# Neighbour rows on SyncE's queue into three buffers, and bulk transfers on ScalarE's queue

## The edit

SyncE loads rows for 13 steps (88, 142, ... 736) in place of 11, into three buffers in turn, each with a semaphore of its own, up to three steps ahead. The reload of x (eight transfers) is issued by ScalarE, ahead of its histograms. The zeros of the sums are issued by ScalarE in eight pieces, at steps 140, 210, ... 630.

```diff
-    BY_SP = [k for k in range(P // 2, GS) if k % (P // 2) == P // 4]
+    BY_SP = list(range(88, 740, 54))
+    SPARES = 3
...
-        spare = growf[:, FREE + ROWB * P:FREE + ROWB * P + D]
+        spare = [growf[:, FREE + ROWB * P + i * D:FREE + ROWB * P + (i + 1) * D] for i in range(SPARES)]
...
+        PIECES = 8
+        zero_steps = {140 + 70 * i: i for i in range(PIECES)}
...
             sp.wait_ge(s_x1d, 16 * LOADS)
-            for c in range(LOADS):
-                n0, n1 = c * LN, min((c + 1) * LN, NT - 1)
-                sp.dma_start(xa[:, n0:n1, :], x[n0 * P:n1 * P, :].rearrange("(n p) d -> p n d", p=P)).then_inc(s_xr, 16)
-            sp.dma_start(xa[0:LAST, NT - 1, :], x[(NT - 1) * P:N, :]).then_inc(s_xr, 16)
-
             sp.wait_ge(s_idx, 1)
             at = [sp.alloc_register(f"row{i}") for i in range(HS)]
             for j, k in enumerate(BY_SP):
-                if j:
-                    sp.wait_ge(s_step, BY_SP[j - 1] + 1)
+                if j >= SPARES:
+                    sp.wait_ge(s_step, BY_SP[j - SPARES] + 1)
...
-                        sp.dma_start(spare[e0 + i:e0 + i + 1, :], x1_d[bass.ds(node, 1), :]).then_inc(s_sprow, 16)
-
-            sp.dma_start(sums_d[0:E2, :].rearrange("(p t) w -> p (t w)", p=P).rearrange("p (q z) -> p q z", z=P),
-                         every(zero[:, 0:P], RUN * W // P)).then_inc(s_adz, 16)
+                        sp.dma_start(spare[j % SPARES][e0 + i:e0 + i + 1, :], x1_d[bass.ds(node, 1), :]).then_inc(s_sprow[j % SPARES], 16)
...
+            act.wait_ge(s_x1d, 16 * LOADS)
+            for c in range(LOADS):
+                n0, n1 = c * LN, min((c + 1) * LN, NT - 1)
+                act.dma_start(xa[:, n0:n1, :], x[n0 * P:n1 * P, :].rearrange("(n p) d -> p n d", p=P)).then_inc(s_xr, 16)
+            act.dma_start(xa[0:LAST, NT - 1, :], x[(NT - 1) * P:N, :]).then_inc(s_xr, 16)
+
             def histogram(h):
...
+            def zero_sums(i):
+
+                q = RUN * W // P // PIECES
+                act.dma_start(sums_d[0:E2, :].rearrange("(p t) w -> p (t w)", p=P).rearrange("p (q z) -> p q z", z=P)[:, i * q:(i + 1) * q, :],
+                              every(zero[:, 0:P], q)).then_inc(s_adz, 16)
+
             blocks = {ready(b) + ACT_BLOCK: b for b in woven}
             for k in range(GS):
+                if k in zero_steps:
+                    zero_sums(zero_steps[k])
```

More of the change, by code:

```diff
@@ L190, in gnn_moe @@
     COUNTED = step_hist(HB - 1) + 8
+    assert all(k % P for k in BY_SP)
     assert COUNTED + 8 < GS and step_up(PB) < GS
@@ L349, in gnn_moe @@
         wins = growf[0:1, FREE:FREE + ROWB * P].bitcast(i32)
-        spare = growf[:, FREE + ROWB * P:FREE + ROWB * P + D]
-        assert FREE + ROWB * P + D <= GR * HT * W
+        spare = [growf[:, FREE + ROWB * P + i * D:FREE + ROWB * P + (i + 1) * D] for i in range(SPARES)]
+        assert FREE + ROWB * P + SPARES * D <= GR * HT * W
         def row_indices(p):
@@ L494, in gnn_moe @@
         s_row = [sem(f"s_row{g}") for g in range(RB)]
-        s_sprow, s_gidx, s_gsp = sem("s_sprow"), sem("s_gidx"), sem("s_gsp")
+        s_sprow = [sem(f"s_sprow{i}") for i in range(SPARES)]
+        s_gidx, s_gsp = sem("s_gidx"), sem("s_gsp")
         s_zero, s_adz = sem("s_zero"), sem("s_adz")
@@ L746, in _ @@
             pool.iota(icol, pattern=[[1, RUN]], base=0, channel_multiplier=0).then_inc(s_icol, 1)
-            pool.wait_ge(s_adz, 16 * 3)
+            pool.wait_ge(s_adz, 16 * (2 + PIECES))
             pool.wait_ge(s_seidx, 1)
@@ L979, in _ @@
                 experts(i)
-            act.wait_ge(s_adz, 16 * 3)
+            act.wait_ge(s_adz, 16 * (2 + PIECES))
             for i in range(LAG, LAG + 2):
@@ L1094, in _ @@
             v(dve.tensor_copy(edf, edi))
-            for p in sorted({k % P for k in BY_SP}):
-                v.mark(dve.tensor_copy(row_indices(p), esf[p:p + 1, :, :].rearrange("p c e -> p (c e)")))
+            v.mark(dve.tensor_copy(growf[:, FREE:FREE + ROWB * P].bitcast(u32), esf.rearrange("p c e -> p (c e)")))
             v.wait()
@@ L1778, in _ @@
                 if k in BY_SP:
-                    pe.wait_ge(s_sprow, 16 * P * (BY_SP.index(k) + 1))
-                    given = spare
+                    j = BY_SP.index(k)
+                    pe.wait_ge(s_sprow[j % SPARES], 16 * P * (j // SPARES + 1))
+                    given = spare[j % SPARES]
                 else:
```

## The program it belongs to

```python
# N = 6250 nodes, D = 256
h = layernorm(x)
support = h @ make_octonion_mul(gnn_weight)
msgs = edge_weight[:, None] * support[src]
out = segment_sum(msgs, dst)                     # dst is sorted
x = x + tanh(batchnorm(out) * gamma + beta)

f = layernorm(x)
g = (f @ W_gat).reshape(M, HEADS, NUM_EXPERTS)   # 4 heads, 4 experts
e = leaky_relu(a_src[src2] + a_dst[dst2])        # src2, dst2: edge_index and self loops
alpha = softmax of e over the edges of one dst2
scores = layernorm(segment_sum(g[src2] * alpha) + b_gat).mean(heads)
x = x + sum over the top 2 experts of weight * (gelu(f @ W1 + b1) @ W2 + b2)
```

## The kernel as it stood

| what | value |
|---|---|
| median time | 2274.07 us |
| the profiled execution's own time | 2278.52 us |
| its span in the profile | 2276.7 us |
| GpSimd busy | 1601.1 us, 70% |
| TensorE busy (matmul) | 1858.7 us, 82% |
| ScalarE busy | 1050.7 us, 46% |
| VectorE busy | 1031.1 us, 45% |
| chain that ended last | GpSimd 53%, issue 19%, TensorE 13%, DMA 7% |

### Its profile

The page is one execution under the profiler, slowest core; times in us unless marked ns, Lnnn a source line. Parts: engine busy times, 40 slices in busy tenths (PEclk is TensorE's granted clock), DMA queues, the critical chain, the costliest instruction groups (busy, mean ns, idle before and its releaser), DMA issues.

```text
span 2276.7 us, 42238 instructions
## 1 busy us (share of the span) xinstructions
PE 1858.7 (82%) x8979; PEld 1546.0 (68%) x8979; DVE 1031.1 (45%) x3863; ACT 1050.7 (46%) x3307; POOL 1601.1 (70%) x1659
## 2 busy tenths in 40 slices
PE   1688888888889777777799999999999999981048
PEld 1678778777888767767757777777777777660037
DVE  7766665566565666664800132231322222131347
ACT  6765666667666766304162333333333333330036
POOL 0777777777777777774577777777777777777370
PEclk7555555665655565555569999999999999995569
DMA  8933333333333333392622122221222222227376
GB/s 271 254 105 104 104 105 107 106 102 105 106 104 106 105 105 104 105 302 84 201 45 48 36 54 43 54 61 43 54 44 53 61 43 54 43 55 245 94 239 210
DMA packets 176660, 242.75 MB, mean 107 GB/s; under 512 B 48554, under 2 KB 133481, under 8 KB 176308
## 3 DMA queue, kind: packets, MB, share of 16 engines
q0 software_dynamic: 64912, 111.38, 20.3%
q1 hardware_dynamic: 99860, 90.86, 12.8%
q10 hardware_dynamic: 11664, 38.28, 4.3%
HBM read 166.83 MB, written 73.54 MB: 106 GB/s over the span
## 4 chain that ended last, share of the span: by engine, by line
POOL 53%; issue 19%; PE 13%; DMA 7%; ACT 3%; DVE 3%; SPq 2%; POOLq 0%; DVEq 0%; ACTq 0%
POOL grow L767 32%; POOL regC L741 19%; PE bank L1790 6%; DMA regC<-x_d,regE 4%; PE bank L1885 2%; PE bank L1727 2%; DMA srt_d<-srt 2%; POOL adst_d L752 2%; SPq L610 2%; ACT regA L802 1%; ACT ol L819 1%; ACT ohf L820 1%; PE bank L1883 1%; PE bank L1695 1%; PE bank L1754 1%
## 5 line engine op out<-in xcount | busy, mean ns | idle before, releaser
L741 POOL DMA_INDIRECT regC<-x_d,regE x771 | 757.2, 982 | 285.1 <-issue 219.1
L767 POOL DMA_INDIRECT grow<-node_d,srt x771 | 741.8, 962 | 235.1 <-issue 234.7
L1790 PE MATMUL bank<-regC 128*128 128x64 f32 x3084 | 661.5, 392 | 153.6 <-DMA regC<-x_d,regE 131.9
L1790 PEld LDWEIGHTS bank<-regC 128*128 128x128 f32 x3084 | 623.1, 301 | 185.7 <-DMA regC<-x_d,regE 154.0
L819 ACT ACTIVATE ol<-iof,sint 128x128 bf16<-128x128 f32 x1024 | 400.4, 391 | 48.2 <-PE bank L1695 48.1
L933 ACT ACTIVATE ol<-bank,b1s 128x256 f32<-128x256 f32 (+1 forms) x400 | 175.9, 472 | 488.4 <-PE bank L1848 457.0
L1847 PE MATMUL bank<-regC,ol 128*128 128x256 f32 x1568 | 385.1, 389 | 15.2 <-ACT ol L933 15.2
L1328 DVE TENSOR_TENSOR regB<-regB,bank 128x128 f32 x782 | 224.9, 288 | 369.5 <-PE bank L1790 347.1
L1837 PE MATMUL bank<-regB,regC 128*128 (+2 forms) x1600 | 377.0, 387 | 11.5 <-ACT ol L933 11.0
L1837 PEld LDWEIGHTS bank<-regB,regC 128*128 128x128 f32 x1600 | 293.8, 192 | 88.1 <-issue 33.7
L1847 PEld LDWEIGHTS bank<-regC,ol 128*128 128x128 f32 x1568 | 290.1, 191 | 90.6 <-issue 54.0
(11 more groups left out here) (343 smaller groups left out, 1549.6 us busy)
## 6 DMA issues: line engine op xcount, KB each, us to landing
grow<-node_d SPq DMA_DIRECT2D x1664, 0.1 KB
y_d<-regA ACTq DMA_DIRECT2D x49, 512.0 KB
grow<-x_d SPq DMA_DIRECT2D x1408, 1.0 KB
x_d<-regA SPq DMA_DIRECT2D x14, 896.0 KB, 4.1
regC<-x_d,regE POOLq DMA_INDIRECT x771, 3.3
grow<-node_d,srt POOLq DMA_INDIRECT x771, 2.4
sums_d<-zero SPq DMA_DIRECT2D x1, 12288.0 KB
sums_d<-regA ACTq DMA_DIRECT2D x32, 384.0 KB, 2.4
```

The lines of the kernel that those rows point to most:

```text
L741: pool.indirect_dma_start(rows[:, i % RS, :], None, x1_d, bass.IndirectOffsetOnAxis(ap=step_src[:, k:k + 1], axis=0)).then_inc(landing(i)[ ...
L767: pool.indirect_dma_start(gslot(h)[:, t, :], None, node_d, bass.IndirectOffsetOnAxis(ap=srcu[:, h * HT + t:h * HT + t + 1], axis=0)).then_ ...
L1790: ins = pe.matmul(slot(k)[:, m * WN:(m + 1) * WN], given[:, m * P:(m + 1) * P], onehot[:, k % OS, :], start=True, stop=True)
```

## Measured

Run time stayed within half a per cent, up by 0.2%.

The changed kernel takes 2279.03 us (median of 19 runs, 2275.54 to 2284.70), the kernel before 2275.82 us (19 runs, 2272.76 to 2277.32): a ratio of 1.002, 95% interval 1.0013 to 1.0027. The change makes the kernel slower by 3.2 us (0.2%: little, but the interval leaves out 1), where the prediction had 2266 us and faster.

What follows compares the result with a forecast made beforehand. The prediction took GpSimd's issue of 771 gathers to bound the graph layer, then a chain of waits through the sorted words. 2274.1 - 15.9 (gains) + 8 (stall) = about 2266 us, range 2256 to 2275 us.

Steps and rivals of the forecast that it cites:

- the stall of the reload: GpSimd in the graph layer, from about 90 us, waiting for TensorE's first histogram at step 15: some 8 us lost.
- on an empty queue: ScalarE's issue of the reload of x ahead of its first histogram: 15 to 20 us, histogram ending near 97 us.
- the unlikely way to 2279 us: Reload issue on ScalarE takes the full 28 us, stall about 18 us; slower by over 0.2% had chance 0.11.
- pieces of the zeros delaying GpSimd: Graph layer: a few pieces delay GpSimd too, added to the 18 us stall to reach 2279 us; no separate size.
- VectorE's wait of 13.3 us: After the graph layer, VectorE's wait for the sorted words, held behind the zeros: the whole 13.3 us goes, no more.
- some 30 us: After the graph layer: with the zeros on another queue, the sorted words come back some 30 us sooner.
- Two gathers fewer: GpSimd in the graph layer: two gathers fewer save 2 x 1.28 = 2.6 us.
- the three buffers: SyncE's deeper prefetch of rows in the graph layer: frees nothing, as no wait shows TensorE held by SyncE rows.
- the 15.9 us of the forecast: Sum of the predicted gains: 13.3 us of VectorE's wait for the words and 2.6 us of gathers.

## Looking back

### Why the prediction was wrong: the stall of the reload was sized at 8 us and was 19

**The main cause.** The change has a gain and a loss of about equal size, and the loss is a little larger. The loss: ScalarE issues the reload of x ahead of its first histogram, is held by this for 28.4 us, TensorE waits 21.3 us for the histogram, and GpSimd, which sets the pace of the graph layer, stands still for 19.0 us. The gain: without the zeros ahead of it the store of the sorted words is no longer held, worth 15.9 us when the zeros alone were moved. With the reload put back on SyncE and all else as changed, the kernel took 2260.5 us against the changed kernel's 2279.0 us; with the reload alone moved to ScalarE it took 2291.2 us against 2275.9 us before.

**The step that failed.** The prediction said that the reload would take 15 to 20 us to issue "on an empty queue", that the first histogram would end near 97 us, and that GpSimd would stand still for some 8 us from about 90 us. The path was right, and the stall began where it said, after the gather that ended at 88.7 us. The term that was mis-sized is the issue: it took 28.4 us, so that the histogram only began at 97.2 us, and GpSimd went on at 107.7 us. The 8 to 13 us that were missing in the issue are the 11 us that were missing in the stall. ScalarE's queue was empty; the DMA engines were not. The windows of the trace of the changed kernel (from and to, length, busy us and instructions of TensorE, its weight loads, VectorE, ScalarE and GpSimd, granted clock, DMA share, GB/s) show them full all through the issue, a share of 1 or a little more:

```profile
68.00:72.00 4.00, 0.66 (x4) 0.47 (x3) 1.73 (x7) 1.70 (x14) 2.98 (x3) 0.50 1.20 138
72.00:82.00 10.00, 7.28 (x34) 7.28 (x35) 5.99 (x22) 0.00 (x0) 7.45 (x8) 0.50 1.04 340
82.00:95.00 13.00, 2.37 (x12) 2.18 (x11) 3.33 (x12) 0.00 (x0) 5.15 (x6) 0.50 1.08 346
95.00:100.00 5.00, 0.00 (x0) 0.00 (x0) 0.00 (x0) 2.82 (x11) 0.00 (x0) 0.50 0.96 306
100.00:110.00 10.00, 4.36 (x33) 4.35 (x34) 1.46 (x6) 10.00 (x40) 1.89 (x2) 0.50 0.10 33
```

The trace of the kernel before has them full in the same stretch (1.06 from 72 to 82 us, 1.09 from 82 to 95 us). Issued from SyncE, ahead of the neighbour rows, with all else as changed, the same eight transfers took 27.9 us. So an empty queue did not shorten the issue, and the 28.4 us that the kernel before already showed on SyncE (26.31 us for seven transfers, 2.11 us for the last) was the figure to take over unshortened. Full DMA engines alone do not hold an issue, though. The changed kernel's SyncE issued 61 single-row transfers in that stretch at their usual 218 ns, the median of all 1664 (shortest, median and longest in ns, first and last start in us):

```profile
L600 SPq DMA_DIRECT2D grow<-x_d x61: 217/218/392, 67.1 to 96.9; - x61
```

ScalarE's first bulk transfer took 0.44 us too. What was held is a row of bulk transfers, one right behind the other on one queue; how many of them it takes was not tried. The prediction had the issue of 28 us with a stall of 18 us, as the unlikely way to 2279 us; that this is the measured time is luck, since that sum by itself gives 2276 us, and the rest was put down to pieces of the zeros delaying GpSimd, which did not happen. The Trainium skill (DMA: Bandwidth & Descriptors, section "Issuing engines are not separate DMA queues") says that transfers started by the scalar, sync or gpsimd engine run on the same 16 DMA engines; the traces are in line with it, 28.4 us on one queue and 27.9 us on the other. The same section calls the time to initiate a transfer usually small beside the transfer; for transfers in a row it was not here: 0.44 us for the first, but 23.77 us for five later ones, and the issue ended at 97.1 us, only a few us before the DMA share fell from 0.96 (95 to 100 us) to 0.10 (100 to 110 us).

**The gain was right.** The prediction said that the store of the sorted words was held 34.2 us behind the zeros of the sums, and that without them VectorE's wait of 13.3 us would go. With the zeros alone moved to ScalarE, in eight pieces, the store took 0.39 us to issue, the wait was gone, and the kernel took 2260.0 us, 15.9 us less than before (8 to 19 us by the interval). The last load of the words was issued 42 us earlier than before, where the prediction had some 30 us; as it said, the gain is not that but the wait that goes. In the profiled executions the stretch between the two gather stages went from 109.5 to 95.3 us, as GpSimd's second wait for the table, 15.6 us, went and its scatters took 2.1 us longer. So the 13.3 us is borne out within what these runs can tell, and the whole gain is the zeros'.

**Two gathers fewer: not seen.** The prediction gave 2.6 us to the two steps that SyncE takes over. The gather stage with 769 gathers and no stall (the reload put back on SyncE) took 988.4 us, with 771 gathers (only the zeros moved) 987.5 us, and the medians are 2260.5 and 2260.0 us. One gather took 982 ns on average in the first and 978 ns in the second, and 4 ns on each of 770 gathers is 3 us. So a gain of 2.6 us is within what these runs scatter, neither shown nor excluded. The two kernels differ in the three buffers as well, which thus bring nothing that shows, as the prediction said; they were not tried by themselves.

**The sum with the measured term.** 2275.8 - 15.9 + 19.0 = 2278.9 us, against 2279.03 us measured. That the 15.9 us of the forecast (13.3 + 2.6) is also what the zeros alone gave is partly luck, as the two gathers were not seen. The loss was 18.5 us by the two medians (changed, and with the reload put back), but 15.3 us (12 to 20 us) where the reload alone was moved in the kernel before, with a stall of 17.0 us; so the sum is good to a few us, not to a tenth.

### What to carry to other kernels

An engine that issues several bulk transfers in a row can be held by them: eight loads took 28.4 us to issue on ScalarE and 27.9 us on SyncE. Another engine's queue, even an empty one, did not make that shorter, and the question is what stands behind them on that engine. Ahead of the first piece of work that a paced pipeline needs, they cost their issue less the slack behind them: here the first histogram began 27.3 us later, TensorE needed its columns only 6 us after they used to be ready, GpSimd's ring covered 2 us more, and 19.0 us of stall were left. One transfer behind each piece of work cost nothing that showed (2259.8 us, against 2260.5 us with all of them on SyncE). And a bulk write that nobody awaits soon should not be right ahead of a small store that somebody does: here that alone was worth 15.9 us. The zeros went to another queue, into pieces and to an earlier time at once; which of these was needed was not tried.

### What the runs showed that was not expected

- The issue of the eight transfers took 28.4 us on ScalarE, whose queue had nothing ahead of them, and 27.9 us when they were put back on SyncE, whose queue had other transfers ahead of them.
- In the kernels whose words came early, GpSimd's 49 scatters of the table took 1030 ns each on average, 988 ns before, and 50.4 to 50.5 us in all, against 48.4 us: 2.1 us of what the earlier words bring. Two scatters make up the difference, the third and the fourth. In the changed kernel (GpSimd's timeline, then the windows ahead of them and around them):

```profile
1090.34 1.60 POOL L750 DMA_INDIRECT adst_d<-tab,sidx  x1 [0.30 <-issue]
1092.25 2.55 POOL L750 DMA_INDIRECT adst_d<-tab,sidx  x1 [0.30 <-issue]
1081.00:1088.00 7.00, 7.00 (x38) 7.00 (x37) 6.07 (x24) 5.76 (x9) 0.35 (x1) 0.50 0.00 0
1088.00:1100.00 12.00, 10.85 (x58) 10.76 (x56) 11.86 (x37) 7.30 (x12) 9.75 (x8) 0.50 0.03 2
```

  SyncE's loads of the expert weights are issued ahead of them, from 1064 to 1071 us, but the DMA engines moved nothing from 1081 to 1088 us (a share of 0.00, then 0.03), so these loads are an unlikely reason; the cause stays open.
